# Row loads of the messages stage in seven paced pieces, and node rows of the last stage loaded ahead

### What is the reference?

```python
h = relu(layernorm(x))                        # x after the first layer
xc, xn = h[row], h[col]                       # row = src, col = dst
mask = sigmoid(relu(xc @ W1[:d] + xn @ W1[d:] + b1) @ W2 + b2)
seg_sum = segment_sum(mask, row)              # over all edges of a source
agg = segment_sum(mask / (seg_sum[row] + 1e-09) * xn, row)
deg = segment_sum(ones, row)
out_emb = where(deg > 0, 0.5 * h + 0.5 * agg, h)
x = x + relu(out_emb @ Wl + bl)
```

### What was edited?

The row load of a chunk becomes seven transfers of two columns each. From chunk 4 on, each piece waits until the scatter-adds of three chunks earlier have come to a given point, so the pieces are handed out one for each pair of adds. In the last eight row loads, 50 transfers of node rows (two rows a partition, 130 KB each) are issued between the pieces: they fill the node tiles of the first ten chunks of the node update. These tiles are now shared by both stages, and the node update has ten sets of tiles in place of seven and loads no node rows for its first ten chunks.

```diff
--- before.py
+++ after.py
@@ -47,7 +47,7 @@
 
 NC = 10
 NB = 5
-NB_OUT = 7
+NB_OUT = 10
 NCHUNKS = N // (P * NC)
 TAIL = N - NCHUNKS * P * NC
 NGROUP = 3
@@ -174,6 +174,22 @@
         self.pool_past = m.sem("pool_past")
         self.sp_past = m.sem("sp_past")
         self.trash = m.sb("trash", [P, 1])
+
+
+class Ahead:
+
+
+    PIECES = NC // 2
+
+    def __init__(self, m):
+        self.x1 = [m.sb(f"no_x{i}", [P, NC, HW]) for i in range(NB_OUT)]
+        self.x_in = m.sems("no_x_landed", NB_OUT)
+
+    def fetch(self, sp, pairs, i):
+
+        buf, j = i // self.PIECES, 2 * (i % self.PIECES)
+        rows = pairs[buf * P * NC:(buf + 1) * P * NC, 0:HW].rearrange("(p j) f -> p j f", p=P)
+        sp.dma_start(self.x1[buf][:, j:j + 2, :], rows[:, j:j + 2, :]).then_inc(self.x_in[buf], 16)
 
 
 class Edges:
@@ -1274,7 +1290,7 @@
 
 
 
-def messages(nc, m, k, e, halves, h_rev, sums):
+def messages(nc, m, k, e, ahead, pairs, h_rev, sums):
 
 
 
@@ -1325,6 +1341,12 @@
         m.sem("me_step"), m.sem("me_dotted"), m.sem("me_masked"), m.sem("me_msg_done"), m.sem("me_to_done"),
         m.sem("me_v_done"), m.sem("me_v_kept"), m.sem("me_out_free"))
     STEPS = 4 + NT
+    halves = pairs.rearrange("n (two f) -> (n two) f", two=2)
+    PIECES = 7
+    LATE = 8
+    FETCHES = NB_OUT * Ahead.PIECES
+    PACE = 3
+    LEAD = 4
 
     assert NT % 2 == 0 and TG % 2 == 0 and EC % 2 == 0 and N + 2 * P <= P * T + P
 
@@ -1381,11 +1403,24 @@
 
         @block.sync
         def _(sp):
-            def chunk(c, b, turn):
+            def chunk(c, b, paced=True, fetches=()):
                 wait_apart(sp, k.sp_past, ends_in, c - 1)
-                sp.dma_start(h_in[b][:, :, :], h_rev[:, bass.ds(c * EC, EC), :]).then_inc(landed[b], 16)
-
-            edge_chunks(sp, chunk)
+                for i in range(PIECES):
+                    if paced:
+                        wait_apart(sp, k.sp_past, added, 16 * (EC * (c - PACE) + 2 * i - LEAD))
+                    js = slice(i * (EC // PIECES), (i + 1) * (EC // PIECES))
+                    sp.dma_start(h_in[b][:, js, :], h_rev[:, bass.ds(c * EC + i * (EC // PIECES), EC // PIECES), :]).then_inc(landed[b], 16)
+                    if i < len(fetches):
+                        ahead.fetch(sp, pairs, fetches[i])
+
+            for c in range(PACE + 1):
+                chunk(c, c % 2, paced=False)
+            with sp.Fori((PACE + 1) // 2, (ECHUNKS - LATE) // 2) as t:
+                chunk(2 * t, 0)
+                chunk(2 * t + 1, 1)
+            for i in range(LATE):
+                c = ECHUNKS - LATE + i
+                chunk(c, c % 2, fetches=range(FETCHES * i // LATE, FETCHES * (i + 1) // LATE))
 
         @block.vector
         def _(v):
@@ -1480,7 +1515,7 @@
         @block.scalar
         def _(act):
             def spread(c, b, turn):
-                act.wait_ge(landed[b], 16 * (turn + 1))
+                act.wait_ge(landed[b], 16 * PIECES * (turn + 1))
                 wait_past(act, scanned, c)
                 act.activation(ends[:, :, 1:SLOTS].rearrange("p f j -> p j f"), h_in[b][:, :, :], ACT.Copy).then_inc(ends_in, 1)
                 act.activation(keep[:, :, 1:SLOTS], e.go_on_rev[:, bass.ds(c * EC, EC)].unsqueeze(1).to_broadcast([P, HF, EC]),
@@ -1561,17 +1596,16 @@
 
 
 
-def nodes_out(nc, m, k, pairs, sums, out):
-
-
-    x1 = [m.sb(f"no_x{i}", [P, NC, HW]) for i in range(NB_OUT)]
+def nodes_out(nc, m, k, ahead, pairs, sums, out):
+
+
+    x1, x_in = ahead.x1, ahead.x_in
     total = [m.sb(f"no_total{i}", [P, NC, AGG]) for i in range(NB_OUT)]
     mixed = [m.sb(f"no_mixed{i}", [P, NC, D]) for i in range(NB_OUT)]
     turned = [m.sb(f"no_turned{i}", [P, NGROUP, P]) for i in range(2)]
     small = [m.sb(f"no_small{i}", [P, 6, NC]) for i in range(NB_OUT)]
     ps_t = [m.ps(f"no_ps_t{i}") for i in range(2)]
     ps_y = [m.ps(f"no_ps_y{i}") for i in range(2)]
-    x_in = m.sems("no_x_landed", NB_OUT)
     sum_in = m.sems("no_sum_landed", NB_OUT)
     stored = m.sems("no_stored", NB_OUT)
     biased, norm_done = m.sem("no_biased"), m.sem("no_norm_done")
@@ -1589,7 +1623,8 @@
                     p, n = coming.parts, coming.tiles
                     wait_apart(sp, k.sp_past, stored[coming.buf], 16 * coming.turn)
                     sp.dma_start(total[coming.buf][0:p, 0:n, :], coming.rows(sums, slice(0, AGG))).then_inc(sum_in[coming.buf], 16)
-                    sp.dma_start(x1[coming.buf][0:p, 0:n, :], coming.rows(pairs, slice(0, HW))).then_inc(x_in[coming.buf], 16)
+                    if not (isinstance(coming.c, int) and coming.c < NB_OUT):
+                        sp.dma_start(x1[coming.buf][0:p, 0:n, :], coming.rows(pairs, slice(0, HW))).then_inc(x_in[coming.buf], 16)
                 if now:
                     wait_apart(sp, k.sp_past, res_done, now.c + 1)
                     sp.dma_start(now.rows(out, slice(0, D)), x1[now.buf][0:now.parts, 0:now.tiles, 0:D]).then_inc(stored[now.buf], 16)
@@ -1638,7 +1673,7 @@
                     v.tensor_scalar(s[0:p, 2, 0:n], s[0:p, 1, 0:n], 1.0, None, op0=ALU.add).then_inc(step, 1)
                 elif part == 2:
                     v.wait_ge(step, STEPS * ch.c + 2)
-                    v.wait_ge(x_in[ch.buf], 16 * (ch.turn + 1))
+                    v.wait_ge(x_in[ch.buf], 16 * (ch.turn + Ahead.PIECES))
                     wait_past(v, norm_done, ch.c - (NB_OUT - 1))
                     v.tensor_tensor(s[0:p, 4:6, 0:n], x[0:p, 0:n, D:HW].rearrange("p j two -> p two j"),
                                     s[0:p, 2, 0:n].unsqueeze(1).to_broadcast([p, 2, n]), op=ALU.mult).then_inc(biased, 1)
@@ -1764,8 +1799,10 @@
         run(nodes_in, e, x, by_src, by_dst, pairs, spent)
         run(attention, e, by_src, by_dst, pairs, h_rev, sums, joint)
         run(joints, e, x, pairs, h_rev, joint)
-        run(messages, e, pairs.rearrange("n (two f) -> (n two) f", two=2), h_rev, sums)
-        run(nodes_out, pairs, sums, out)
+        with ExitStack() as late:
+            ahead = Ahead(Mem(nc, late))
+            run(messages, e, ahead, pairs, h_rev, sums)
+            run(nodes_out, ahead, pairs, sums, out)
 
 
 # ---- launch: one core; inputs and outputs as the reference has them ----
```

### Where does the old version spend its time?

The page is one execution under the profiler, slowest core; times in us unless marked ns, Lnnn a source line. Parts: engine busy times, 40 slices in busy tenths (PEclk is TensorE's granted clock), DMA queues, the critical chain, the costliest instruction groups (busy, mean ns, idle before and its releaser), DMA issues. The chain is left out here.

```text
span 3301.3 us, 35326 instructions
## 1 busy us (share of the span) xinstructions
PE 1297.3 (39%) x8254; PEld 1180.9 (36%) x8254; DVE 1989.0 (60%) x5877; ACT 1191.4 (36%) x2702; POOL 2186.9 (66%) x1974
## 2 busy tenths in 40 slices
PE   0788888212211221122125333333333333320776
PEld 0787878212211221122125233323333233320555
DVE  3667666577677767777656434443454344430999
ACT  1777777233333333333212112111211121110887
POOL 3777775477777777777637777777777777874000
PEclk9888888655655565556557566656665666565999
DMA  2688888434443444344323333333333333333998
GB/s 74 241 298 309 309 302 307 168 126 133 131 148 126 132 131 147 126 134 132 103 73 58 63 61 60 53 61 62 63 50 61 61 63 51 52 39 58 327 323 253
DMA packets 307531, 451.60 MB, mean 137 GB/s; under 512 B 39676, under 2 KB 243638, under 8 KB 302484
## 3 DMA queue, kind: packets, MB, share of 16 engines
q1 hardware_dynamic: 194388, 313.41, 27.2%
q0 software_dynamic: 113088, 137.57, 21.6%
HBM read 209.39 MB, written 261.01 MB: 142 GB/s over the span
## 5 line engine op out<-in xcount | busy, mean ns | idle before, releaser
L1352 POOL DMA_INDIRECT sums<-me_out,me_to x392 | 634.9, 1620 | 194.7 <-issue 107.9
L871 POOL DMA_INDIRECT node_pairs<-at_out,put_at x392 | 413.5, 1055 | 145.6 <-issue 118.6
L864 POOL DMA_INDIRECT at_src<-by_src,src_at x392 | 373.4, 953 | 156.0 <-issue 109.1
L1345 POOL DMA_INDIRECT me_prod<-node_pairs,me_at x392 | 388.4, 991 | 128.3 <-issue 118.8
L606 POOL DMA_INDIRECT dst_rows<-in_x_dram,in_dst_at x392 | 370.2, 944 | 153.5 <-issue 113.8
L1070 PE MATMUL at_ps_t<-ident,at_h 128*128 128x128 f32 x392 | 101.5, 403 | 833.7 <-ACT at_h L1051 741.2
L1070 PEld LDWEIGHTS at_ps_t<-ident,at_h 128*128 128x128 f32 x392 | 71.4, 211 | 849.7 <-ACT at_h L1051 849.3
L1543 PE MATMUL me_ps_q<-w_dst,me_turned 128*128 128x128 f32 x784 | 142.1, 345 | 420.0 <-DVE me_prod L1462 420.0
L1543 PEld LDWEIGHTS me_ps_q<-w_dst,me_turned 128*128 128x128 f32 x784 | 130.7, 255 | 430.2 <-issue 426.8
L1404 DVE SCALAR_TENSOR_TENSOR me_same<-me_ps_r,me_keys,upto 128x128 f32<-128x128 f32 x392 | 115.4, 348 | 271.7 <-PE me_ps_r L1521 271.6
L1554 PE MATMUL me_ps_v<-me_msg,me_same 128*128 128x130 f32 x784 | 173.1, 353 | 202.9 <-DVE me_msg L1475 202.9
(11 more groups left out here) (259 smaller groups left out, 4602.0 us busy)
## 6 DMA issues: line engine op xcount, KB each, us to landing
node_pairs<-pair_rows SPq DMA_DIRECT2D x39, 1300.0 KB
at_dst<-by_dst SPq DMA_DIRECT2D x28, 924.0 KB, 6.8
by_src<-src_rows SPq DMA_DIRECT2D x39, 660.0 KB
by_dst<-dst_rows SPq DMA_DIRECT2D x39, 660.0 KB
sums<-zeros SPq DMA_DIRECT2D x28, 910.0 KB, 4.5
no_total<-sums SPq DMA_DIRECT2D x39, 650.0 KB, 7.0
no_x<-node_pairs SPq DMA_DIRECT2D x39, 650.0 KB, 7.2
h_rev<-at_h SPq DMA_DIRECT2D x28, 896.0 KB, 3.8
```

Source lines behind the costliest of these rows:

```text
L864: pool.indirect_dma_start(src_rows[b][:, j, :], None, by_src[:, :], bass.IndirectOffsetOnAxis(src_at[b][:, j:j + 1], 0)).then_inc(picked[b ...
L871: pool.indirect_dma_start(pairs[:, :], bass.IndirectOffsetOnAxis(put_at[b][:, j:j + 1], 0), out_rows[b][:, j, :], None, bounds_check=N - 1 ...
L1345: pool.indirect_dma_start(prod[b][:, j, :], None, halves[:, :], bass.IndirectOffsetOnAxis(at_in[b][:, j:j + 1], 0)).then_inc(picked[b], 16)
L1352: pool.indirect_dma_start(sums[:, :], bass.IndirectOffsetOnAxis(at_out[b][:, i:i + 1], 0), out[b][:, i, :], None, compute_op=ALU.add).then ...
```

### What were the times without the change?

| What | Value |
|---|---|
| Median of three executions (lowest, highest) | 3302.11 us (3298.86, 3304.44) |
| Profiled execution: time, span | 3303.03 us, 3301.3 us |
| Busy over the span: GpSimd, VectorE, TensorE, ScalarE | 66%, 60%, 39%, 36% |
| First row load of the messages issued | 1690.9 us |
| First load of the node update issued | 3043.19 us |
| Size of one row load, of one load of node rows | 896.0 KB, 650.0 KB |
| Moved in 3100 to 3250 us, all transfers | 324 to 326 GB/s |

### What was predicted before the run?

GpSimd's queue was taken to bound the messages and VectorE the node update; 3302 less 41.5 (waits), plus 3 (remnants) and 2 (node rows), less 2 (first node-row wait) and 3 (ramp), gave about 3260 us, range 3244 to 3282.

### Did it help?

New time over old: 0.9868, so faster.

The changed kernel takes 3259.32 us (median of four; 3257.42 to 3261.86) against 3303.28 us (four; 3298.86 to 3306.45): the ratio is 0.9868, with a 95% interval of 0.9851 to 0.9885. It is faster, by 44.0 us in the medians and by 41.2 us between the two profiled spans (3301.3 and 3260.1 us).

The account below looks back on a forecast made before the run.

Parts of the forecast that it names:

- GpSimd's adds set the pace, and the row loads cause their waits: Messages stage: GpSimd's queue sets the pace; all 23 waits put down to the 28 row loads, 41.5 us lost.
- A whole load costs 2.7 us of delay; a seventh costs 0.4 us, which fits into the 0.9 us to spare: Messages stage: 896 KB delays adds 1.8 + 0.86 = 2.7 us; a seventh, 0.4 us, fits; nearly all 41.5 us back.
- the sum behind it: Messages: pair lands 2.0 us after second add's end, GpSimd returns after 2.9 us; a 0.4 us piece fits between.
- the time to spare: Messages: about 0.86 us by which a pair's landing may slip before GpSimd, back from its gathers, must wait.
- About 3 us of remnants in the messages, and 2 us lost to the node rows on top: Messages: about 3 us of waits remain; 130 KB node-row pieces in the last eight chunks lose perhaps 2 us.
- The node update gains the first wait for node rows, 2 us, and perhaps 3 us more of its ramp: Node update, bound by VectorE: saves only its first node-row wait, 2.05 us, and perhaps 3 us of ramp.
- The sum: Whole kernel: 3302 - 41.5 + 3 + 2 - 2 - 3 = about 3260 us.
- the 5 us set aside for the messages: Messages stage: allowance of 3 us for remnants and 2 us for node rows, added to the forecast time.
- Every small transfer holds up the adds by 0.3 us beyond the spare time, and the kernel takes 3321 us: Messages rival: 7 x 24 pieces and 50 node pieces cost 65 us against 46.5 us won; slower given 0.05.

### Why the time came out as forecast, and which steps of the forecast did not

The main cause of the gain: in the kernel before, 22 of the 24 loads of 896 KB that went out while the adds ran did so within 0.7 us of the moment at which GpSimd began the second scatter-add of a pair, and held back the landing of that pair, for which the next pair waits. The 23 waits cost 41.5 us beyond the usual 0.30 us each; the changed kernel has none, and the stretch from the first add to the last gather fell from 1208.7 to 1167.7 us. That is 40.9 of the 41.2 us between the two profiled spans.

- **GpSimd's adds set the pace, and the row loads cause their waits.** Right. All 23 waits of the kernel before follow a row load; of the other five loads four went out before the adds began, and one 1.40 us after the start of a second add, with the usual 0.30 us behind it. With the row load alone changed, in seven paced pieces or whole but paced, the stretch is 1167.1 and 1167.3 us, as short as with the whole change.

- **A whole load costs 2.7 us of delay; a seventh costs 0.4 us, which fits into the 0.9 us to spare.** The half on the whole load fails as a rule: sent out as the pair before had landed, 2.86 us ahead of the second add, the same 896 KB lengthened the wait of no pair that followed a load, and the kernel took 3257.3 us, 0.9887 of the time before. Sent out 0.33 us ahead, it made 24 waits, 33.6 us in all, and the ratio was 0.9951. So a large transfer costs the adds something only at a bad moment. The forecast named the moment only in passing (the pacing issues a piece just as a pair lands) and gave the gain to the size. The half on the pieces came out, no wait being left, but not by the sum behind it. In the changed kernel a piece moved from 1.9 to 1.1 us before the second add began (medians), when no add was moving, so there was no delay to fit into the time to spare. Even 0.32 us ahead of the second add, 140 of 147 pieces were through before that add moved; in the seven pairs where they met, the add's last packet came 0.3 us later at most, which did fit.

The kernel before shows the moment too. Its load at 1823.98 us went out 1.04 us ahead of the second add, and the wait after it was 0.43 us, where a load 0.03 us ahead was followed by a wait of 3.03 us. From the timelines of the kernel before:

```profile
1823.98 0.33 SPq L1386 DMA_DIRECT2D me_h<-h_rev  x1
...
1825.02 1.58 POOL L1352 DMA_INDIRECT sums<-me_out,me_to  x1 [0.30 <-issue]
...
1829.63 1.62 POOL L1352 DMA_INDIRECT sums<-me_out,me_to  x1 [0.43 <-DMA sums<-me_out,me_to]
```

The DMA packets (the trace's record of what the DMA engines moved, entry by entry) show what the moment does. An undisturbed second add has all its packets between 2.1 and 3.2 us after the start of its instruction. The three lines below are what moved from 2.0 to 3.2 us after three such starts (queue, packets, MB, share of the DMA engines); q0 carries GpSimd's transfers and q1 SyncE's loads. First an add of the kernel before with no load near it (start 2521.18 us; 2523.20 to 2524.40 us), then the one with a load 0.03 us ahead (2527.57 us; 2529.60 to 2530.80 us), then one with a paced whole load 2.84 us ahead (1865.32 us; 1867.35 to 1868.55 us):

```profile
q0 software_dynamic: 144, 0.07, 64.2%
...
q1 hardware_dynamic: 47, 0.34, 91.3%
...
q0 software_dynamic: 144, 0.07, 64.2%
```

In the second only the load moved, and nothing of GpSimd's. A whole load moves from about 1 us to 4 us after its issue or later (4.6 us in the kernel before, median). Sent out at the start of the second add, it is in the middle of this when the add's packets are due 2.15 us after that start, and they came at 3.8 us. Sent out 2.86 us ahead, it is through before then, and they came at 2.15 us. It did hold back the first add of the pair, whose first packet came 2.8 us after its start in place of 2.2 us, but its last packet still came ahead of the second add's, and the pair lost nothing.

- **About 3 us of remnants in the messages, and 2 us lost to the node rows on top.** Both were put too high. No remnant was left in the changed kernel. Beside the kernel with pieces alone (1167.1 us) the stretch of 1167.7 us leaves 0.6 us to the 50 transfers of node rows, which share the moment of the pieces; the stretches of the other kernels without such waits differ by as much (1166.3 to 1167.9 us), so no loss is shown.

- **The node update gains the first wait for node rows, 2 us, and perhaps 3 us more of its ramp.** The first half was right: from the last add to the end it took 265.8 us in place of 267.8 us, 2.0 us less (and 267.9 to 269.6 us in the other kernels, which all load node rows there). The further 3 us did not come. With node rows at hand VectorE's first mixing starts 2.0 us earlier, counted from the first load of the stage (8.7 in place of 10.7 us). The second wait for node rows, 1.76 us in the kernel before, went as well, but VectorE now waits 2.29 us at this place for ScalarE to normalise the first chunk, so nothing more came of it. Later VectorE is busy for 149.13 of 150 us, as before (149.14), so the transfers saved there were worth nothing.

- **The sum** came out at 3260 us and the median at 3259.3 us. That they agree within 1 us is luck, as errors on both sides cancelled. In the spans, some 4.4 of the 5 us set aside for the messages were not needed, and they were made up by the 3 us of ramp that did not come and 1.6 us by which the messages began later (stages that the change does not touch).

- **Every small transfer holds up the adds by 0.3 us beyond the spare time, and the kernel takes 3321 us:** this rival found no support, not with the pieces 2.86 us ahead of the second add, nor with them 0.32 us ahead of it.

### What carries over to other kernels?

Where a queue of small dependent transfers sets the pace, look at what stands just ahead of each of its long waits. If a large transfer is issued there, two cures are open: cut it into parts and hand them out one for each dependent step, or leave it whole and bind its issue to the moment at which the dependent transfers have just landed; in this kernel either gave the whole 41 us of the stage. Cutting without pacing gave two thirds of it. And a load taken out of a stage that a compute engine fills (149 of 150 us busy) gives back only its first wait.

### What did the runs show of the hardware?

The delay of a pair of scatter-adds by a load of 896 KB hung on when the load was issued, counted as its lead, the time by which it goes out ahead of the start of the pair's second add: 0 with a lead of 2.2 us or more, at most 0.35 us over the usual wait with 1.66 us, 0.8 to 2.1 us over it with 0.14 to 0.47 us (loads from 1850 us on), and up to 3.0 us around zero in the kernel before. The second add's first packet came 2.15 us after the start of its instruction with a lead of 2.86 us, 2.17 us with 2.20 us, 2.50 us with 1.66 us, 3.45 us with 0.33 us and 3.79 us with 0.05 us (medians).

An instruction that counts up a semaphore behind an indirect transfer of GpSimd did not wait until that transfer was issued. With the count behind the first add SyncE sent its load at about the start of that add (2.2 us ahead of the second), and with the count behind the second add still 1.66 us ahead of the second add's own start in the profile. As a mark for the end of such an instruction it is of no use.

Seven pieces in one go delayed the adds less than one load of the same bytes at the same moment: 14.1 us against 41.5 us beyond the usual waits. The Trainium skill, page DMA: Bandwidth & Descriptors, section Queues, rings and completion order, says that each DMA engine goes round the queues that have work for it, packet by packet. The runs agree with it in part. With the pieces in one go both queues moved side by side: from 1912.00 to 1913.75 us 399 packets of SyncE's queue and 148 of GpSimd's, yet waits of 0.55 to 1.3 us remained. Behind a whole load, with packets of 7168 bytes in place of 1024, 47 packets of the load and none of GpSimd's moved in the 1.2 us in which an undisturbed add has all of its own. Whether the add's packets were already queued there, the trace does not show.
